# Edge sorting for a graph network: VectorE's third node comparison of each set placed ahead of the rank sum

## The edit

In VectorE's turn for set n, `heat(n, 2)` stands ahead of `ranks_of(n + 2)` instead of behind it. `parts_of(n + 2)` then follows `ranks_of(n + 2)` directly. No instruction is added, removed or resized.

```diff
                 heat(n, 0)
                 heat(n, 1)
+                heat(n, 2)
                 if has(n + 2):
                     ranks_of(n + 2)
-                heat(n, 2)
-                if has(n + 2):
                     parts_of(n + 2)
                 heat(n, 3)
                 if has(n + 1):
```

## What the kernel has to compute

```python
# layer 0
gathered = edge_vals[:, None] * x[col]
ax = segment_sum(gathered, row, num_segments=12500)
x = layernorm(x + ax @ W + b)
# layer 1
u = segment_sum(x[src], dst) + segment_sum(e_ij, dst)
hid = relu(u @ W1 + b1)
out = hid @ W2 + b2 + x
x = layernorm(x + layernorm(out) * gamma + beta)
```

## Where the time went without the edit

| | before |
|---|---|
| time, median of 3 runs | 4100.07 us (4097.09 to 4100.19) |
| profiled execution, its own time | 4099.35 us |
| span in the profile | 4097.3 us |
| mean granted TensorE clock | 0.853 of full speed |
| busy: TensorE / VectorE / ScalarE / GpSimd | 74% / 58% / 30% / 61% |
| 800 to 1200 us: TensorE / VectorE / ScalarE / GpSimd busy | 336.75 / 334.45 / 262.49 / 247.70 us |
| `ranks_of`, VectorE L957: 119 instructions | 212.6 us busy, 163.8 us idle before them |

### Profiler output for the unedited kernel

One profiled execution on the slowest core, in us unless ns is written; L12 is line 12 of the kernel. 1 busy time (PEld: TensorE's weight loads), 2 busy tenths in 40 slices (PEclk: granted clock), 3 DMA queues, 4 the chain that ended last, 5 costly groups with the idle time before them and its releaser, 6 DMA issues. The chain is left out here.

```text
span 4097.3 us, 80818 instructions
## 1 busy us (share of the span) xinstructions
PE 3032.2 (74%) x23736; PEld 2868.0 (70%) x23736; DVE 2373.0 (58%) x6078; ACT 1226.6 (30%) x3868; POOL 2490.2 (61%) x2391
## 2 busy tenths in 40 slices
PE   0788888888888879999667666766666666666666
PEld 0788887888877879999556656666666666666665
DVE  3788888888888857777523433344434433444343
ACT  0566666666666622222001111111111111111111
POOL 1566666666666610121477777777777777777775
PEclk9988889888899889999767887887878788878887
DMA  9222222222222278888333333333333333333332
GB/s 322 77 103 104 103 101 103 101 101 101 103 104 103 101 255 282 283 283 283 126 103 107 110 109 107 107 109 110 107 108 107 112 107 107 107 111 107 108 107 79
DMA packets 209639, 539.63 MB, mean 132 GB/s; under 512 B 46204, under 2 KB 99708, under 8 KB 197053
## 3 DMA queue, kind: packets, MB, share of 16 engines
q1 hardware_dynamic: 62063, 254.46, 18.4%
q0 software_dynamic: 91328, 237.87, 18.1%
q10 hardware_dynamic: 56206, 46.80, 3.5%
HBM read 370.48 MB, written 168.47 MB: 132 GB/s over the span
## 5 line engine op out<-in xcount | busy, mean ns | idle before, releaser
L1337 POOL DMA_INDIRECT r_rows<-x_rows,r_index x1664 | 1573.2, 945 | 526.9 <-issue 487.5
L1355 PE MATMUL r_ps_sum<-r_hot,r_rows 128*128 128x128 f32 x3328 | 613.3, 341 | 659.5 <-DMA r_rows<-x_rows,r_index 658.0
L1355 PEld LDWEIGHTS r_ps_sum<-r_hot,r_rows 128*128 128x128 f32 x3328 | 524.6, 240 | 737.4 <-DMA r_rows<-x_rows,r_index 736.8
L795 PE MATMUL a_ps_rows<-a_window,a_at_hot 128*128 128x128 f32 x3808 | 608.3, 309 | 183.3 <-DVE a_at_hot L997 179.2
L722 POOL DMA_INDIRECT lines<-a_rows,a_target x476 | 506.1, 1063 | 330.5 <-ACT a_rows L882 268.2
L1435 DVE TENSOR_TENSOR ut<-ut,r_ps_sum 128x128 f32 x208 | 60.1, 289 | 1108.4 <-PE r_ps_sum L1355 1108.4
L795 PEld LDWEIGHTS a_ps_rows<-a_window,a_at_hot 128*128 128x128 f32 x3808 | 534.6, 217 | 205.0 <-issue 151.3
L882 ACT ACTIVATE a_rows<-a_ps_rows,a_weight 128x128 f32<-128x128 f32 x1904 | 543.7, 371 | 320.2 <-PE a_ps_rows L795 316.1
L1352 PE MATMUL r_ps_sum<-r_hot,r_attr 128*128 128x128 f32 x3328 | 597.1, 339 | 25.3 <-DVE r_hot L1419 22.1
L1352 PEld LDWEIGHTS r_ps_sum<-r_hot,r_attr 128*128 128x128 f32 x3328 | 555.7, 252 | 37.3 <-DVE r_hot L1419 25.3
L1158 PE MATMUL b_ps_ax<-b_hot,b_part 128*128 128x128 f32 x3920 | 463.3, 278 | 33.2 <-DVE b_hot L1213 31.1
(11 more groups left out here) (165 smaller groups left out, 3533.2 us busy)
## 6 DMA issues: line engine op xcount, KB each, us to landing
b_part<-lines SPq DMA_DIRECT2D x98, 1320.0 KB, 6.1
r_attr<-edge_attr_dram SPq DMA_DIRECT2D x207, 512.0 KB, 3.5
r_rows<-x_rows,r_index POOLq DMA_INDIRECT x1664, 2.5
lines<-empty_line ACTq DMA_DIRECT2D x6, 4224.0 KB, 32.7
a_window<-x_dram SPq DMA_DIRECT2D x119, 64.0 KB, 1.8
lines<-a_rows,a_target POOLq DMA_INDIRECT x476
b_xin<-x_dram ACTq DMA_DIRECT2D x97, 64.0 KB, 3.2
x_rows<-x_sb ACTq DMA_DIRECT2D x97, 64.0 KB
```

The lines of the kernel that those rows point to most:

```text
L795: done = pe.matmul(ps_rows[g % 2][:, r * P:(r + 1) * P], at_hot[:, g, r * P:(r + 1) * P], window[:, q, :], start=True, stop=True)
L1337: pool.indirect_dma_start(rows[:, q, t, :], None, x1_rows, bass.IndirectOffsetOnAxis(index[:, q, t:t + 1], 0)).then_inc(rows_gathered[q], 16)
L1355: done = pe.matmul(ps_sum[u][:, 0:WIN], rows[:, 2 * u + h, t, :], hot[:, 2 * u + h, t, :], start=False, stop=h == 1 and t == HALF - 1)
```

## Timing with the edit

Run time stayed within half a per cent, up by 0.42%.

| | before | after |
|---|---|---|
| time, median | 4100.57 us (4097.09 to 4106.45, 15 runs) | 4119.02 us (4103.83 to 4127.9, 15 runs) |
| ratio to before | | 1.0042, 95% interval 1.0034 to 1.0051 |
| profiled execution, its own time | 4099.35 us | 4127.9 us |
| span in the profile | 4097.3 us | 4125.9 us |
| mean granted TensorE clock, whole span | 0.853 | 0.828 |

The kernel became 0.42% slower. The profiled execution is the longest of its 15, so its 28.6 us of extra span overstate the 18.5 us between the medians. The span and the last rank sum place the loss: that sum starts 30.4 us later, and what follows it takes 2671.2 us before and 2669.4 us after. The whole loss lies in the sorting, which in the kernel before runs up to about 1447 us, its last scatter to memory, and not only to 1390 us.

What follows compares the result with a forecast made beforehand. VectorE and GpSimd were taken to bound each sorting set in turn, about 11.24 us whatever the clock. Saving 0.53 us against 0.58 us mean delay gave +0.05 us a set, about 6 us, shaded to 4103 us, range 4075 to 4130.

Steps and rivals of the forecast that it cites:

- The saving: In each sorting set, the row split starts as the rank sum ends, without the third comparison between: some 0.53 us saved.
- The delay: Rank sum starts late, awaiting the third comparison's spread behind the first fetch: nil at full clock, 0.58 us on average.
- this share: Of fifteen sets read, delay nil in five, below 0.55 us in six, 1.5 to 1.9 us in four.
- The sum: Saving and delay over the sorting's sets nearly cancel: +0.05 us a set, about 6 us in all, shaded towards zero.
- The slower case that the prediction named: In the sorting, half the sets start the rank sum 1.6 us late: cost 0.27 us a set, time about 4132 us.
- The gap itself: VectorE idles 1.69 us after two comparisons, awaiting GpSimd's product; the third comparison, 0.74 us, is put there.

## Afterwards

### Why the prediction was nearly right, and what it mis-sized

**The main cause.** The kernel became slower, 4119.02 us against 4100.57, because the rank sum now waits in nearly every set for the third comparison, and that for a spread which TensorE does only behind its first fetch. In the profiled executions the sum started 0.03 us behind GpSimd's product before and 0.76 us behind it after, a cost of 0.73 us a set against a saving of 0.47 us. With the change kept and the spread done ahead of that fetch, the gap fell to 0.05 us and the kernel took 4040.95 us; with the same move of the spread in the kernel before it took 4098.44 us, against 4098.48 us for the kernel before run beside them. So both moves together gain 1.45%, either alone nothing or a loss.

**The saving.** The prediction had the row split follow the sum directly once the comparison was gone from between them, and put that at 0.53 us a set. The split did come 0.55 us earlier (1.81 us behind the start of the sum instead of 2.36). But up to the block counts only 0.47 us remained, since the split itself, now directly behind the sum, had a median of 268 ns instead of 166 ns. With the spread moved forward the split took 176 ns and the saving was 0.52 us. The mechanism was right, its size by 0.06 us too large in the changed kernel.

**The delay.** The prediction took it from sets of the kernel before: third spread's end, plus the comparison, against the start of the sum. It gave nothing at full clock, 1.6 us at the lower clock, and 0.58 us on average over fifteen sets. The two sizes came out near: 0.24 us in 68 sets and 1.65 us in 39. The share did not. Four of fifteen long delays became 39 of 107, and the mean 0.73 us. Fifteen sets were not too few: the same reading of 113 sets of the trace before gives 30 long delays and a mean of 0.59 us.

**The step that failed** is that this share was carried over: the clock of the kernel before was taken to hold after the change. It did not: the granted clock in the stretch from 200 to 1380 us fell from 0.89 to 0.80. The third comparison ends earlier after the change, so TensorE's third fetch no longer waits for it (the fetches' waits for comparisons fell from 167.6 us in all to 8.1 us); the pause moved on to the wait for the block counts, 26.1 us in all before and 149.0 us after. TensorE then ran the first of a set's spreads at a mean clock below 0.75 in 108 of 111 sets (before: 57 of 114) and the first fetch in 52 of 111 (before: 29 of 113), and those steps stand ahead of the spread which the moved comparison waits for. When the third fetch was made to wait for the end of the sum, so that the pause stood ahead of it again, the clock rose to 0.84, the delay fell to 0.54 us and the time to 4102.67 us. That run also shifts TensorE's steps against VectorE's, so it supports the clock's part without isolating it. And the place of the pause is not all: with the spread moved forward the pause stayed at the block counts, 123.8 us in all, and the clock was 0.87. Why the clock fell thus stays open. That the time now hangs on it shows in the 15 runs of the changed kernel: the fastest, 4103.83 us, had the highest clock over the span, 0.844, and the slowest, 4127.9 us, the lowest, 0.828. The 19 later runs of the kernel before have clocks of 0.850 to 0.861 and lie within 4096.03 to 4102.11 us, in no such order.

Behind a pause of some 1.5 us TensorE did the first spread at a mean clock below 0.75 in 108 of 111 sets of the changed kernel. The Trainium skill, page "TensorE: Matmul & The Clock Gate", section "A second HAM failure mode: psum-queue depth-cycling", tells of a kernel in which frequent short pauses between groups of matmuls swing the clock between its two levels. The trace agrees in that the level swings in one set: its windows show 1.00, then 0.87 with 0.13 us of work in 1.54 us, then 0.50. What exactly makes it fall here no run shows.

**The sum.** The forecast was +0.05 us a set, shaded to 4103 us, with a range of 4075 to 4130 us. The profiled execution has 11.48 - 11.22 = +0.26 us a set, about 30 us over 119 sets; the median has 18.5 us, or 0.16 us a set. If the saving was 0.47 us there too, the delay in the median execution was about 0.63 us, an estimate; of the 0.11 us by which the forecast missed it, about half is then the saving and half the delay. The time fell within the range, but the direction was not foreseen: faster, same and slower had been given 0.32, 0.33 and 0.35. The slower case that the prediction named, half of the sets late by 1.6 us and 4132 us in all, comes near the slowest execution in its sum (0.27 us a set against 0.26) and not in its terms: 39 of 107 sets were late, and the others lost 0.24 us each instead of nothing.

**The gap itself.** That VectorE stood idle 1.69 us while GpSimd worked was read rightly, and so was the doubt whether the moved work could start within it. The Trainium skill, page "PSUM — Partial Sum Buffer", section "Engine vs sequencer instructions", says that matmuls start and complete in program order. The trace agrees: behind a first fetch of 2.06 us the spread ended at 815.73, and done ahead of the fetch it was over at 842.02, 0.60 us before GpSimd's product, though it took 0.63 us instead of the 0.39 us at full clock.

### What to carry to other kernels

Before moving work into an engine's idle gap, ask when its operand is ready, not only whether the gap is long enough: work that arrives late ahead of a critical instruction holds that instruction in an in-order list. Where the operand comes from another engine's list, move its producer forward together with its consumer; each move alone brought nothing or a loss here, both together 57.5 us. And a share of sets at half clock, read from a trace, belongs to that order of work: here it rose when VectorE's order alone changed.

### What the runs showed of the hardware

The granted clock of TensorE changed by 0.09 (0.89 to 0.80) though no instruction of TensorE was added, removed or moved; only VectorE's order changed, and with it where TensorE pauses. How much the place of the pause did is not isolated. And VectorE's small row split (128x14) took 268 ns in the median right behind the rank sum, against 166 ns with a comparison between them and 176 ns right behind the sum in the run with the spread moved forward; what lengthens it in the changed kernel was not tried.
